# Layer norm's first part and projection copies on ScalarE, four neighbouring nodes to a partition

### Which function is being tuned?

```python
# layer 0
h = maximum(layernorm(x), 0.0)
x = x + (matmul((adj == 1), h) + h)
# layer 1
h = maximum(layernorm(x), 0.0)
wh = h @ weight_w
e = leaky_relu((wh @ a_src)[:, None] + (wh @ a_dst)[None, :], 0.01)
att = softmax(where(adj > 0, e, -1e9), axis=1)
x = x + (att @ wh + bias)
```

### Which lines change?

Node numbering: in a superblock of 512 nodes, partition q now holds the four neighbours 4q to 4q+3 and not q, q+128, q+256, q+384, so that loads of x and stores of the result are runs of 1 KB, not 256 bytes. The packing's weight blocks then take every fourth byte of the clamped rows. The layer-1 norm's mean, centring, square and variance go from VectorE (`centre`) to ScalarE (`norm`), where ScalarE's `root` stood (r = 2); VectorE's `scale` goes from r = 3 to r = 4. The copies of the projection out of PSUM go from VectorE to ScalarE (`take_wh`, r = 6), with one small operation (`limit`) left on VectorE; the last turn and the work after it keep the old forms.

```diff
         ident = sb("ident", [P, P], F32)
         ones = sb("ones", [P, P], F32)
         pack4 = sb("pack4", [P, W4], BF16)
-        s_col = sb("s_col", [P, T], F32)
-        d_col = sb("d_col", [P, T], F32)
+        sd = sb("sd", [P, T, 2], F32)
+        s_col, d_col = sd[:, :, 0], sd[:, :, 1]
         w_cat = sb("w_cat", [D, D + 2], F32)
         wh_mean = sb("wh_mean", [P, D], F32)
         bias_b = sb("bias_b", [P, D], F32)
...
         QUART = N // 4
         adj_in = region(0, 32 * KB, I32).rearrange("p (s n) -> p s n", s=4)
         clamped_adj = region(32 * KB, 8 * KB, FP8).rearrange("p (s t i) -> p s t i", s=2, t=HALF)
+        by_block = region(32 * KB, 8 * KB, FP8).rearrange("p (s t i b) -> p s t b i", s=2, i=P, b=SUP)
         words4 = region(40 * KB, 4 * KB, U16).rearrange("p (s t w) -> p s t w", s=4, t=HALF)
         mask0 = region(44 * KB, 8 * KB, U8).rearrange("p (s t i) -> p s t i", s=2, t=HALF)
         h_parts = region(52 * KB, 24 * KB, BF16).rearrange("p (t c d) -> p t c d", t=T, c=3)
...
         tmp = region(30 * KB, T * 4, F32)
         x1_all = region(32 * KB, 16 * KB, F32).rearrange("p (t d) -> p t d", t=T)
 
-        x_rows = x.rearrange("(t q) d -> q t d", q=P)
-        out_rows = out.rearrange("(s b q) d -> s q b d", q=P, b=SUP)
-        adj_rows = adj.rearrange("(b q) j -> b q j", q=P)
-        x_sups = x.rearrange("(s b q) d -> s q b d", q=P, b=SUP)
+        x_rows = x.rearrange("(s q b) d -> q s (b d)", q=P, b=SUP)
+        out_rows = out.rearrange("(s q b) d -> s q b d", q=P, b=SUP)
+        adj_rows = adj.rearrange("(s q b) j -> s b q j", q=P, b=SUP)
+        x_sups = x.rearrange("(s q b) d -> s q b d", q=P, b=SUP)
         x1_sups = x1_dram.rearrange("s q (b d) -> s q b d", b=SUP)
         wh_sups = wh_dram.rearrange("s q (b d) -> s q b d", b=SUP)
         s_sups = s_dram.rearrange("a (s i) -> s a i", i=SUPW)
...
             sem("pair_masks"))
         pair_done, pair_copied = sem("pair_done"), sem("pair_copied")
         pair_stored = [sem("pair_stored0"), sem("pair_stored1")]
+        limit_ready, act_chain = sem("limit_ready"), sem("act_chain")
         scaled, high_ready, high_taken, mid_ready = (
             sem("scaled"), sem("high_ready"), sem("high_taken"), sem("mid_ready"))
         partial_chain, partial_ready = sem("partial_chain"), sem("partial_ready")
...
             @block.sync
             def _(sp):
                 for k in range(2):
-                    sp.dma_start(x_all[:, k], x_rows[:, k * HALF:(k + 1) * HALF, :]).then_inc(x_in[k], 16)
+                    sp.dma_start(x_all[:, k].rearrange("p (s b) d -> p s (b d)", b=SUP),
+                                 x_rows[:, k * (NS // 2):(k + 1) * (NS // 2), :]).then_inc(x_in[k], 16)
 
                 def body(turn, pair=None):
                     for m in range(4 * NB):
...
                         else:
                             sp.wait_ge(clamped, done(turn * (4 * NB) + m + 1 - 4))
                         sp.dma_start(adj_in[:, m % 4, :],
-                                     adj_rows[turn * NB + m // 4, :, (m % 4) * QUART:(m % 4 + 1) * QUART]
+                                     adj_rows[turn, m // 4, :, (m % 4) * QUART:(m % 4 + 1) * QUART]
                                      ).then_inc(adj_landed[m % 4], 16)
                 turns(sp, body)
 
...
                     nc.vector.scalar_tensor_tensor(out=h1, in0=h1, scalar=0.0, in1=over_d(inv),
                                                    op0=ALU.max, op1=ALU.mult).then_inc(h1_ready, 1)
 
+                got = psum[:, 6, 0:SUP * (D + 2)].rearrange("p (k n) -> p k n", k=SUP)
+
+                def limit(sup):
+
+                    dve.wait_ge(projected, done(sup + 1))
+                    dve.wait_ge(exp_ready, done(sup))
+                    nc.vector.tensor_scalar(d4, got[:, :, D + 1], SAFE, None, ALU.min).then_inc(limit_ready, 1)
+
                 def take_wh(sup):
 
                     dve.wait_ge(projected, done(sup + 1))
                     dve.wait_ge(g_built, done(sup))
                     dve.wait_ge(wh_stored, sup * 16 + 16)
-                    got = psum[:, 6, 0:SUP * (D + 2)].rearrange("p (k n) -> p k n", k=SUP)
                     nc.vector.tensor_copy(wh[:, :, 0:D], got[:, :, 0:D])
-                    nc.vector.tensor_copy(s_col[:, bass.ds(sup * SUP, SUP)], got[:, :, D])
-                    nc.vector.tensor_copy(d_col[:, bass.ds(sup * SUP, SUP)], got[:, :, D + 1])
+                    nc.vector.tensor_copy(sd[:, sup * SUP:sup * SUP + SUP, :], got[:, :, D:D + 2])
                     nc.vector.tensor_copy(small[:, 5, :], got[:, :, D])
                     nc.vector.tensor_scalar(d4, got[:, :, D + 1], SAFE, None, ALU.min).then_inc(wh_copied, 1)
 
...
                 clamp(0, 0)
                 for stage, k in ((2, 0), (1, 1), (2, 1)):
                     norm_early(stage, k)
-                LINKS = NB + 4 + 5
+                LINKS = NB + 5
                 count = [0]
 
                 def body(turn, pair=None):
...
                             add_parts(turn, r // 2 - 1)
                         if first(turn):
                             pass
-                        elif r == 2:
-                            centre(turn - 1)
-                        elif r == 3:
+                        elif r == 4:
                             scale(turn - 1)
+                        elif r == 6 and last_turn(turn):
+                            take_wh(turn - 1)
                         elif r == 6:
-                            take_wh(turn - 1)
+                            limit(turn - 1)
                         for j in range(2 if pair is not None else 0):
                             if r == SPREAD_AT[j]:
                                 spread_pair(pair, j)
...
                     wait_apart(pe, evacuated, done(n + 1 - 2))
                     for t in range(HALF):
                         last = nc.tensor.matmul(psum[:, r % 2, t * W4:(t + 1) * W4],
-                                                clamped_adj[:, r % 2, t, :], pack4[:, :], start=True, stop=True)
+                                                by_block[:, r % 2, t // SUP, t % SUP, :], pack4[:, :], start=True, stop=True)
                     last.then_inc(packed, 1)
 
                 def multiply(turn, r):
...
                     act.wait_ge(x1_ready, sup + 1)
                     act.dma_start(x1_sups[sup], x1_sup).then_inc(x1_stored, 16)
 
-                def root(sup):
-                    act.wait_ge(var_ready, sup + 1)
+                def root():
+                    act.wait_ge(var_ready, 1)
                     nc.scalar.activation(small[:, 1, :], small[:, 2, :], ACT.Sqrt).then_inc(dev_ready, 1)
+
+                def norm(sup):
+
+                    LN = 4
+                    act.wait_ge(turned, done(sup))
+                    for b in range(SUP):
+                        last = nc.scalar.activation(square[:, b, :], x1_sup[:, b, :], ACT.Copy,
+                                                    accum_out=small[:, 0, b:b + 1])
+                    last.then_inc(act_chain, 1)
+                    act.wait_ge(act_chain, sup * LN + 1)
+                    nc.scalar.activation(small[:, 6, :], small[:, 0, :], ACT.Copy, scale=-1.0 / D).then_inc(act_chain, 1)
+                    act.wait_ge(act_chain, sup * LN + 2)
+                    for b in range(SUP):
+                        last = nc.scalar.activation(h1[:, b, :], x1_sup[:, b, :], ACT.Identity, bias=small[:, 6, b:b + 1])
+                    last.then_inc(centred, 1)
+                    act.wait_ge(centred, done(sup + 1))
+                    for b in range(SUP):
+                        last = nc.scalar.activation(square[:, b, :], h1[:, b, :], ACT.Square,
+                                                    accum_out=small[:, 7, b:b + 1])
+                    last.then_inc(act_chain, 1)
+                    act.wait_ge(act_chain, sup * LN + 3)
+                    nc.scalar.activation(small[:, 2, :], small[:, 7, :], ACT.Copy, scale=1.0 / D, bias=EPS
+                                         ).then_inc(act_chain, 1)
+                    act.wait_ge(act_chain, sup * LN + 4)
+                    nc.scalar.activation(small[:, 1, :], small[:, 2, :], ACT.Sqrt).then_inc(dev_ready, 1)
+
+                def take_wh(sup):
+
+                    act.wait_ge(limit_ready, sup + 1)
+                    act.wait_ge(g_built, done(sup))
+                    act.wait_ge(wh_stored, sup * 16 + 16)
+                    got = psum[:, 6, 0:SUP * (D + 2)].rearrange("p (k n) -> p k n", k=SUP)
+                    nc.scalar.activation(wh[:, :, 0:D], got[:, :, 0:D], ACT.Copy)
+                    nc.scalar.activation(sd[:, bass.ds(sup * SUP, SUP), :], got[:, :, D:D + 2], ACT.Copy)
+                    nc.scalar.activation(small[:, 5, :], got[:, :, D], ACT.Copy).then_inc(wh_copied, 1)
 
                 def copy_turned(sup):
                     act.wait_ge(turned, done(sup + 1))
...
                         if r == 2:
```

(5 more changed lines are left out.)

### What does the profiler show before the change?

The page is one execution under the profiler, slowest core; times in us unless marked ns, Lnnn a source line. Parts: engine busy times, 40 slices in busy tenths (PEclk is TensorE's granted clock), DMA queues, the critical chain, the costliest instruction groups (busy, mean ns, idle before and its releaser), DMA issues. The chain is left out here.

```text
span 1351.5 us, 42845 instructions
## 1 busy us (share of the span) xinstructions
PE 1225.8 (91%) x16749; PEld 1202.3 (89%) x16749; DVE 1136.4 (84%) x2447; ACT 864.6 (64%) x1607; POOL 161.1 (12%) x139
## 2 busy tenths in 40 slices
PE   0787878799999999999999998999999999999997
PEld 0677778799899988998998898999999999999997
DVE  6788888899999999999999658888888877677766
ACT  5523222545454545545554888999999999899892
POOL 3101110210011001100110313111111110000000
PEclk9989989899999999999999999999999999999999
DMA  9899999999999999999997011111111110000000
GB/s 319 313 413 401 420 420 413 350 396 387 391 401 409 389 380 396 409 390 385 408 408 269 25 65 40 41 39 39 39 39 39 40 41 17 17 17 18 9 2 10
DMA packets 73610, 304.20 MB, mean 225 GB/s; under 512 B 23408, under 2 KB 37296, under 8 KB 40752
## 3 DMA queue, kind: packets, MB, share of 16 engines
q1 hardware_dynamic: 53632, 287.73, 54.5%
q10 hardware_dynamic: 19888, 15.20, 3.4%
HBM read 287.76 MB, written 15.14 MB: 224 GB/s over the span
## 5 line engine op out<-in xcount | busy, mean ns | idle before, releaser
L396 PE MATMUL psum<-gparts,arena 128*128 128x195 bf16 x6656 | 573.7, 248 | 11.1 <-DVE arena L380 8.5
L396 PEld LDWEIGHTS psum<-gparts,arena 128*128 128x128 fp8e4 x6656 | 571.5, 97 | 12.7 <-issue 12.1
L345 ACT ACTIVATE arena<-arena,d_col 128x512 int8<-128x512 f32 x848 | 524.5, 709 | 43.7 <-DVE arena L377 41.4
L721 PE MATMUL psum<-arena 128*128 128x192 bf16 x4096 | 381.4, 254 | 8.7 <-DVE arena L509 5.5
L721 PEld LDWEIGHTS psum<-arena 128*128 128x128 fp8e4 x4096 | 355.5, 101 | 12.4 <-issue 9.5
L496 DVE TENSOR_SCALAR arena<-arena 128x2048 fp8e4<-128x2048 int32 x246 | 309.0, 1288 | 26.3 <-DMA arena<-adj 23.8
L876 ACT ACTIVATE arena<-psum 128x512 uint16<-128x512 f32 x128 | 77.3, 606 | 300.4 <-PE psum L704 300.4
L704 PEld LDWEIGHTS psum<-pack,arena 128*128 128x128 fp8e4 x4096 | 116.3, 96 | 106.2 <-issue 105.9
L704 PE MATMUL psum<-pack,arena 128*128 128x16 bf16 x4096 | 121.6, 169 | 93.9 <-DVE arena L496 80.8
L353 DVE TENSOR_SCALAR arena<-words 128x512 uint16<-128x512 uint16 (+1 forms) x424 | 100.7, 311 | 85.9 <-PE psum L396 81.3
L377 DVE TENSOR_TENSOR arena<-arena 128x2048 uint16<-128x2048 uint16 x106 | 131.5, 1241 | 31.0 <-ACT arena L345 26.4
(11 more groups left out here) (124 smaller groups left out, 736.7 us busy)
## 6 DMA issues: line engine op xcount, KB each, us to landing
arena<-adj SPq DMA_DIRECT2D x256, 1024.0 KB, 7.9
partial_sums<-gparts ACTq DMA_DIRECT2D x44, 195.0 KB, 7.4
arena<-partial_sums SPq DMA_DIRECT2D x11, 780.0 KB, 4.4
arena<-s_row SPq DMA_DIRECT2D x16, 256.0 KB, 3.5
wh_rows<-arena ACTq DMA_DIRECT2D x16, 130.0 KB, 9.5
arena<-x ACTq DMA_DIRECT2D x16, 128.0 KB, 6.6
x_rows<-arena ACTq DMA_DIRECT2D x16, 128.0 KB, 6.7
arena<-x_rows SPq DMA_DIRECT2D x16, 128.0 KB, 3.2
```

The costliest lines, as they stand in the source:

```text
L345: last = nc.scalar.activation(sign[:, h % 2, k, :], s_rows[:, par, :], ACT.Sign, bias=d_col[:, t:t + 1])
L396: last = nc.tensor.matmul(psum[:, 4 * par + b, g * 3 * DE:(g + 1) * 3 * DE], m[:, slot, (h % 2) * HC + k, b * P:(b + 1) * P].bitcast(FP8), ...
L721: last = nc.tensor.matmul(psum[:, bank, 0:3 * D], m8[:, t, :], h_parts[:, tt, :, :].rearrange("p c d -> p (c d)"), start=False, stop=(tt = ...
```

### How long did it take before?

| | |
|---|---|
| time, median of 3 | 1359.0 us (1349.64 to 1359.13) |
| the profiled execution | 1353.3 us, span 1351.5 us |
| TensorE (PE) busy | 1225.8 us (91%) |
| VectorE (DVE) busy | 1136.4 us (84%) |
| ScalarE (ACT) busy | 864.6 us (64%) |
| adjacency loads | 256 of 1 MB |
| DMA packets under 512 B | 23,408 of 73,610 |

### What was predicted before the run?

VectorE, transfers and TensorE were taken as all close to full in the first 735 us, TensorE alone after. Plus 5 to 15 us over eleven turns, against 3 to 5 at the start and 4 in turns 1 to 4: 1357 us, range 1330 to 1384.

### Faster or slower?

New time over old: 1.0117, so slower.

The changed kernel takes 1370.37 us (median of 5 runs) against 1354.29 us before: ratio 1.0117, 95% interval 1.0098 to 1.0137. It is 16 us slower. The forecast was 1357 us.

A forecast was written before the change was run, and what follows sets the result against it.

The forecast's parts named there:

- the mechanism: Turns with pair work: VectorE saves 2.75 us, ScalarE's norm takes 4 us, part 4's evacuation comes late, stalling VectorE about 4.2 us.
- VectorE's relief: Eleven turns with pair work: VectorE loses 2.10 us of norm and about 0.65 us of copies, 2.75 us a turn.
- the sum of a turn: Turns with pair work: stall of about 4.2 us against 2.75 us saved, plus 1.5 us; over eleven turns plus 5 to 15 us.
- The absorption: Eleven turns with pair work: some of the plus 1.5 us a turn is absorbed by idle time VectorE has now.
- the credits: Start: first norm 3 to 5 us earlier from 1 KB pieces of x; turns 1 to 4 may gain another 4 us.
- slower by over 1%: Whole kernel: the outcome of a time more than 1% above the kernel before; chance 0.27.
- The alternative that was named: Eleven turns: ScalarE's part costs 2 us, no stall, transfers' pace, 2 us shorter each; 1330 us; faster by over 1%: 0.33.
- the strongest way to a slower kernel: Packing: strided weights load slower; the forecast took every fourth byte to load as fast as before. No size or own chance given.

### Why was the prediction wrong?

**The main cause.** The changed kernel took 1370.4 us against 1354.3. It is slower because ScalarE now does the norm, and after it eight signs, before it evacuates (copies out of PSUM) the packed words of a turn's part 4, which VectorE must unpack next. Ten turns in which blocks of layer 1 are multiplied as well (pair work) went from 454.4 to 474.5 us. VectorE was busy 26.0 us less, but waited 38.2 us for ScalarE's evacuations where it had waited for none, and 9.8 us more for the adjacency. With ScalarE's order alone changed, so that the evacuation of part 4 follows the norm at once and the eight signs come after it, the wait for evacuations fell to 3.5 us, the ten turns took 443.8 us and the whole kernel 1340.4 us, 1.1% faster than the kernel before and not 1.2% slower. The wait for the adjacency stayed at 13.0 us in that order, after 13.3, so it is not what made the difference.

**Right: the mechanism.** The prediction put the norm at 4 us on ScalarE, from the intervals of smaller and larger activations; it took 3.76 us in the turn looked at. It took VectorE's relief as 2.75 us a turn; it was 2.6. It expected VectorE to stand about 4.2 us a turn ahead of the unpacking of part 4. There it waited 3.0 us for the evacuation, on the mean of the ten turns, and 0.8 us for the adjacency just ahead of it, 3.7 us together.

**Wrong: the sum of a turn.** From a stall of 4.2 and a relief of 2.75 us the prediction made 1.5 us a turn, and then took part of it off as absorbed by idle time that VectorE had before: 5 to 15 us over eleven turns. Measured were 2.0 us a turn, 20.1 us in ten. The absorption is the step that failed: VectorE stood idle 18.5 us in the ten turns of the kernel before (454.4 less 435.8 busy) and 64.6 us in the changed kernel (474.5 less 409.9), so the new waits came on top. And a term was missing: a second wait for an evacuation, about 1.1 us in seven of the ten turns, 0.8 us a turn on the mean, where ScalarE has the projection's copies. The prediction counted these copies as a relief of 0.65 us and gave them no wait. With them alone back on VectorE the second wait went, VectorE's work rose by 0.8 us a turn, and the time stayed at 1372.3 us: moving them saved nothing. In the kernel with ScalarE's order changed this wait went too, with the copies still on ScalarE; why the two together make it stays open. Of the longer waits for the adjacency, 7.6 of 13.3 us stand just ahead of the unpacking of part 4 and are within the 3.7 us above.

**Too large: the credits.** The start and turns 1 to 4 were to give 7 to 9 us. At the start the first norm was to come 3 to 5 us forward, from loads of x in larger pieces. Its first activation on ScalarE starts at 13.51 us before and at 11.66 after, 1.9 us earlier, and at 11.57 to 11.61 in the three other kernels with the renumbering. The lead of 3.3 us at VectorE's addition in turn 1 is that of one execution: the three others have it at 81.4 to 83.0 us, where the changed kernel has 79.8 and the kernel before 83.0. At turn 5 the lead is 4.9 us; in the two other kernels with the norm on ScalarE it is 2.3 and 3.0, and with the renumbering alone 1.0 us. That kernel, with the renumbering alone, took 0.2% less than the one before (0.06 to 0.3%), and its turns with pair work are as before, 45.5 us. With 8 us of credit beside 5 to 15 us of loss the forecast, 1357 us, said no change; with 4.9 beside 20.1 it is a loss of about 15, and with it nearly all of the 16 us. The time lies within the stated range of 1330 to 1384 us, and "slower by over 1%" had been given 0.27.

**Left open: the clock.** The granted clock of TensorE was 0.97 on the mean of the ten turns, after 0.99, and 1.00 with ScalarE's order changed; TensorE's matmuls took 437.4 us of them, after 427.5 and with 424.5 in that order. TensorE waited longer for VectorE's unpacking in the changed kernel (35.4 us over the run, after 5.5), while VectorE's waits there name TensorE with 0.4 us only. That speaks for the lower clock as something that came with the stall. Whether it adds to the loss was not tried by itself.

**The alternative that was named came true only in another order.** The prediction's way to the faster side, a vanishing stall and turns at the transfers' pace, gave 1330 us for a norm of 2 us. Almost without the stall, at a norm of 3.75 us, the kernel took 1340.4 us and its turns 44.4 us, 1.1 us under those of before and not 2. There VectorE was busy 93% of the turns, TensorE's matmuls 96%, the DMA engines all of it: VectorE had 2.3 us less to do in a turn, and less than half of that shows. A full DMA share does not give the transfers' pace, either: it is 1.00 in the turns of before at 392 GB/s and 1.01 here at 404.

**Strided weights cost nothing that shows.** Slower loading of strided weights was named as the strongest way to a slower kernel. The weight load of the packing has a median of 96 ns in the changed kernel and 95 before, and with the renumbering alone the ten turns took 454.8 us against 454.4. The Trainium skill (SBUF — State Buffer, the note on cachelines in "Door 1: The DMA port swizzle") states that SBUF lines are 16 bytes and that consecutive accesses to one line keep full bandwidth, with 16 int8 elements as the free stride. Every fourth byte is four accesses to a line, and the trace agrees with it by those 96 and 95 ns; no run here takes a wider step.

### What carries over to other kernels?

When work moves from a full engine to one with idle time, look at the place in the receiver's list and not at its busy share: ScalarE was about half busy, and 3.76 us of new work a turn at the wrong place cost 30 us of the whole time, against the same change in another order. Measure the slack of what stands behind that place (the time from its end to its first use), less the time by which the relieved engine now arrives earlier; what the new work takes beyond that is a wait. And where several engines are nearly full in one loop, don't take a new wait as absorbed by old idle time; moving the next group of work out of the way can be worth more than the move itself, but the same reordering without the move cost 1.5% here, because half of the signs then stood behind a copy that waits for TensorE, and VectorE waited 19.1 us for them in ten turns.

### What did the runs show that was not expected?

A sum taken along with an activation shows as two instructions: each activation of 128x64 is followed by one that reads the accumulator, 0.19 us by the trace. The four pairs start 1.10 us before the next step. Four activations of the same shape with a bias for each partition and no sum take about as long, 1.07 us. What the sum costs by itself no run here separates.

The same two numbers in ScalarE's order were worth 30 us one way and 22 us the other: with the norm on ScalarE the later signs took the time from 1370.4 to 1340.4 us, without it from 1355.1 to 1377.0.
